# Loading the stacks of q and k as 24-row transfers instead of through a leading dimension of three

**Profiler page.** One profiled execution on the slowest core, in us unless ns is written; L12 is line 12 of the kernel. 1 busy time (PEld: TensorE's weight loads), 2 busy tenths in 40 slices (PEclk: granted clock), 3 DMA queues, 4 the chain that ended last, 5 costly groups with the idle time before them and its releaser, 6 DMA issues. The chain is left out here.

```text
span 1688.4 us, 22070 instructions
## 1 busy us (share of the span) xinstructions
PE 1105.1 (65%) x6496; PEld 772.2 (46%) x6496; DVE 894.7 (53%) x3414; ACT 840.8 (50%) x2110; POOL 171.3 (10%) x256
## 2 busy tenths in 40 slices
PE   1477586765688586673777869566477766767465
PEld 0255364443456355452454637434354644644243
DVE  2254554665663473673674455556467346258355
ACT  1436454554553563562663655544375365356353
POOL 3001000020120100011011100001002010000101
PEclk9979797886878778796787879777588787978777
DMA  4614101012402401102321510100241240010100
GB/s 162 205 75 147 55 1 49 27 32 86 130 23 94 132 1 38 38 1 66 118 66 48 156 43 9 40 29 17 76 145 34 84 129 13 36 40 1 36 6 4
DMA packets 104079, 105.13 MB, mean 62 GB/s; under 512 B 5272, under 2 KB 99728, under 8 KB 100112
## 3 DMA queue, kind: packets, MB, share of 16 engines
q1 hardware_dynamic: 103952, 103.61, 19.0%
HBM read 67.92 MB, written 35.66 MB: 61 GB/s over the span
## 5 line engine op out<-in xcount | busy, mean ns | idle before, releaser
L644 ACT ACTIVATE p_s<-sc_s,nmax 128x256 f32<-128x256 f32 (+1 forms) x768 | 326.4, 482 | 266.2 <-DVE nmax L1089 263.7
L1089 DVE CUSTOM_DVE_ANT_0 sc_s<-bank,mbias,nsc 128x256 f32<-128x256 f32 x512 | 223.5, 479 | 249.5 <-PE bank L819 241.6
L834 PE MATMUL bank<-idt,p_s 128*128 128x128 f32 x1408 | 283.9, 332 | 71.5 <-DVE nmax L1089 50.0
L819 PE MATMUL bank<-k_stack,q_stack 72*128 72x256 bf16 (+1 forms) x768 | 175.9, 326 | 196.8 <-issue 95.1
L834 PEld LDWEIGHTS bank<-idt,p_s 128*128 128x128 f32 x1408 | 200.9, 171 | 134.9 <-issue 87.5
L819 PEld LDWEIGHTS bank<-k_stack,q_stack 72*128 72x128 bf16 x768 | 84.2, 119 | 242.4 <-issue 207.9
L1233 DVE TENSOR_TENSOR hid<-hid,bank 128x1024 f32<-128x1024 f32 x64 | 78.1, 1221 | 165.4 <-PE bank L903 120.3
L1089 DVE CUSTOM_DVE_ANT_0 sc_s<-bank,rel 128x128 f32<-128x128 f32 (+1 forms) x256 | 80.5, 354 | 125.1 <-POOL rel L535 63.2
L911 PE MATMUL bank<-xT,w_s 128*128 128x256 f32 x512 | 141.1, 425 | 0.1
L636 ACT ACTIVATE pT<-bank 128x512 f32<-128x512 f32 (+1 forms) x192 | 107.5, 560 | 51.0 <-PE bank L834 48.8
L919 PE MATMUL bank<-hid,w_s 128*128 128x256 f32 x512 | 128.9, 397 | 6.0 <-DVE hid L1233 6.0
(11 more groups left out here) (153 smaller groups left out, 1521.8 us busy)
## 6 DMA issues: line engine op xcount, KB each, us to landing
g_dram<-g_out SPq DMA_DIRECT2D x64, 256.0 KB, 2.6
rel<-g_dram SPq DMA_DIRECT2D x32, 512.0 KB, 4.0
q_stack<-q_dram SPq DMA_DIRECT2D x24, 576.0 KB
k_stack<-k_dram SPq DMA_DIRECT2D x72, 192.0 KB
g_dram<-g_out SPq DMA_DIRECT2D x64, 128.0 KB, 2.2
rel<-g_dram SPq DMA_DIRECT2D x32, 256.0 KB, 2.8
q_dram<-q_parts SPq DMA_DIRECT2D x24, 192.0 KB, 2.1
k_dram<-k_parts SPq DMA_DIRECT2D x24, 192.0 KB, 2.6
```

The costliest lines, as they stand in the source:

```text
L644: t.done(act.activation(p_s[:, m % 3, lo:hi], sc_s[:, m % 3, lo:hi], ACT.Exp, bias=nmax[:, u, half:half + 1], scale=-1.0), exped)
L819: ins = pe.matmul(bank_[:, lo:hi], q_stack[:, b, u, P * half:P * (half + 1)], k_stack[:, b, u, 0:hi - lo], start=True, stop=True)
L834: ins = pe.transpose(bank_[:, to:to + P], p_s[:, e % 3, lo:lo + P], idt[:, :])
L1089: ins = v.tensor_tensor_reduce(sc_s[:, m % 3, lo:hi], score_bank(m)[:, lo:hi], add, scale, BIG, ALU.add, ALU.min, nmax[:, u, half:half + 1])
```

**Old kernel.**

| what | value |
|---|---|
| median of 3 runs | 1687.63 us (1684.52 to 1691.11) |
| span of the profiled execution | 1688.4 us |
| PE, VectorE, ScalarE, GpSimd busy | 65%, 53%, 50%, 10% |
| all DMA transfers on the queue, share of 16 engines | 19.0% |
| q_stack<-q_dram | 24 transfers of 576 KB |
| k_stack<-k_dram | 72 transfers of 192 KB |
| q_dram<-q_parts, k_dram<-k_parts | 24 each of 192 KB, median 2.1 and 2.6 us from issue to landing |
| score matmuls, L819 | 768, 175.9 us busy |

**Computes.**

```python
# three attentions for each batch element: L0 (relative positions), L1 self, L1 cross
q = (x @ Wq + bq).reshape(B, S, 16, 8).transpose(0, 2, 1, 3)
k = (ctx @ Wk + bk).reshape(B, S, 16, 8).transpose(0, 2, 1, 3)
scores = einsum('bhqd,bhkd->bhqk', q, k) / sqrt(8)        # L0 adds skew(q @ Er.T)
x = x + softmax(masked scores) @ v ...                    # then a mixture of 16 experts per layer
```

**Patch.** q_stack is filled by three transfers of 24 rows, each with the same 24 rows of q_dram. The rows of k_stack are put in another order, parts (0,1,2), (1,2,0), (2,0,1), so that each third is 24 neighbouring rows of k_dram; for that k_dram gets five slots, parts 0, 1, 2, 0, 1, filled by two transfers (of three parts and of two) instead of one. er_stack, loaded once, takes the same order. Each of the nine products is still there once. Semaphore counts follow.

```diff
+KSLOTS = 2 * PARTS - 1
...
-        q_dram, k_dram = (dram(n, (RUNS, PARTS, P, SEQ), BF16) for n in ("q_dram", "k_dram"))
+        q_dram = dram("q_dram", (RUNS, PARTS, P, SEQ), BF16)
+        k_dram = dram("k_dram", (RUNS, KSLOTS, P, SEQ), BF16)
...
-                    sp.dma_start(er_stack[DH * n:DH * n + DH, :], er_dram[n // PARTS]).then_inc(er_loaded, 16)
-
-            def save_parts(run, b, split, parts, to, saved):
-                sp.wait_ge(split, run + 1)
-                sp.dma_start(to[run].rearrange("j p t -> p j t"), parts[:, :, SEQ * b:SEQ * (b + 1)]).then_inc(saved, 16)
+                    part = (n % PARTS + n // PARTS) % PARTS
+                    sp.dma_start(er_stack[DH * n:DH * n + DH, :], er_dram[part]).then_inc(er_loaded, 16)
+
+            def save_q(run, b):
+                sp.wait_ge(q_split, run + 1)
+                sp.dma_start(q_dram[run].rearrange("j p t -> p j t"), q_parts[:, :, SEQ * b:SEQ * (b + 1)]).then_inc(q_saved, 16)
+
+            def save_k(run, b):
+
+                sp.wait_ge(k_split, run + 1)
+                for lo, parts in ((0, PARTS), (PARTS, PARTS - 1)):
+                    sp.dma_start(k_dram[run, lo:lo + parts].rearrange("j p t -> p j t"),
+                                 k_parts[:, 0:parts, SEQ * b:SEQ * (b + 1)]).then_inc(k_saved, 16)
+
+            def rows24(d, slots, run, first):
+
+                return bass.AP(tensor=d.tensor, offset=(run * slots + first) * P * SEQ,
+                               ap=[[HEADS * SEQ, PARTS * DH], [1, HEADS * SEQ]])
 
             def stack_q(run, b):
 
                 sp.wait_ge(q_saved, 16 * (run + 1))
-                src = bass.AP(tensor=q_dram.tensor, offset=run * PARTS * P * SEQ,
-                              ap=[[0, PARTS], [HEADS * SEQ, PARTS * DH], [1, HEADS * SEQ]])
-                sp.dma_start(q_stack[:, b], src).then_inc(q_stacked[run], 16)
+                for n in range(PARTS):
+                    sp.dma_start(q_stack[PARTS * DH * n:PARTS * DH * (n + 1), b],
+                                 rows24(q_dram, PARTS, run, 0)).then_inc(q_stacked[run], 16)
 
             def stack_k(run, b):
 
-                sp.wait_ge(k_saved, 16 * (run + 1))
-                for j in range(PARTS):
-                    src = bass.AP(tensor=k_dram.tensor, offset=(run * PARTS + j) * P * SEQ,
-                                  ap=[[0, PARTS], [HEADS * SEQ, DH], [1, HEADS * SEQ]])
-                    sp.dma_start(k_stack[PARTS * DH * j:PARTS * DH * (j + 1), b], src).then_inc(k_stacked[run], 16)
+                sp.wait_ge(k_saved, 32 * (run + 1))
+                for n in range(PARTS):
+                    sp.dma_start(k_stack[PARTS * DH * n:PARTS * DH * (n + 1), b],
+                                 rows24(k_dram, KSLOTS, run, n)).then_inc(k_stacked[run], 16)
...
-                pe.wait_ge(q_stacked[projection], 16)
+                pe.wait_ge(q_stacked[projection], 16 * PARTS)
```

More of the change, by code:

```diff
@@ L422, in stacks @@
             def stacks(run, b, a):
-                save_parts(run, b, q_split, q_parts, q_dram, q_saved)
+                save_q(run, b)
                 if a == 0:
                     stack_q(run, b)
-                save_parts(run, b, k_split, k_parts, k_dram, k_saved)
+                save_k(run, b)
                 if a:
@@ L614, in project @@
                     if run:
-                        act.wait_ge(saved, 16 * run)
+                        act.wait_ge(saved, (16, 32)[n] * run)
                     for dst in (cols_of(full, b), parts[:, 0, SEQ * b:SEQ * (b + 1)]):
```

**Effect.** The kernel now needs 11.0% less time.

| | before | after |
|---|---|---|
| median | 1686.89 us (4 runs) | 1503.01 us (4 runs, 1498.94 to 1507.52) |
| ratio, 95% interval | | 0.8904 [0.8878, 0.8929] |
| span of the profiled execution | 1688.4 us | 1501.8 us |
| busy PE, VectorE, ScalarE | 1105.1, 894.7, 840.8 us | 1081.1, 895.5, 839.7 us |
| share of 16 engines, main DMA queue | 19.0% | 25.3% |

The kernel became 184 us faster, inside the predicted range and 28 us above the predicted time.

A forecast was written before the change was run, and what follows sets the result against it. The landing of the stacks, on three DMA engines per transfer, was taken as the bound. Savings of 155 (score matmul waits), 30.3 (q_stack waits), about 10 (start) and about 20 (clock) sum to 215 us: 1475 us, range 1435 to 1525.

The forecast's parts named there:

- The waits ahead of the score matmuls: PE's 16 waits before line 819, 186.3 us together: each stacking shortens by about 10.5 us, counted as 155 us saved.
- the seven waits for q_stack alone: PE's waits for q_stack, 30.3 us together: claimed to vanish, as q_stack lands some 6 us sooner.
- once more engines carry a transfer, issuing is the limit: Landing of the stacks: six issues of 0.71 us plus about 2 for the last 192 KB, 6.5 us replacing 17.9.
- the start: Start of the run: claimed to gain about 10 us.
- the clock: PE after waits: granted clock is 0.50 for some ten microseconds; shorter gaps should keep more of it, about 20 us.
- A term that was too large: Wider save of k, five slots in two issues: claimed to give back about 0.7 us in each stacking.
- The other side: Landing of the stacks: rows' own rate limits, 17.9 us stay, 0.8 us added per stacking, 1707 us; chance of slower 0.02.

**Why the prediction was right in sign and range, and 28 us too low.**

**The main cause: each transfer got twelve DMA engines where it had three.** Before, the leading dimension of the source was a broadcast of three; the DMA share stood at 0.18 to 0.19 of 16 while the stacks landed, and 18 us passed from the first issue to the first score matmul. With 24 leading rows the share is 0.70 to 0.80 and it takes 8.8 us. The proof is a run that kept everything of the change (six transfers, no zero step, the new order of parts, the wider save) and only took the 24 rows in an interleaved order with a leading dimension of three: 1690.1 us, against 1688.9 for the old kernel beside it and 1503.0 for the changed one, at a share of 0.19 again. With eight in front it took 1532.4 us at a share of 0.50.

The share of 0.19, 0.50 and about 0.75 of 16 engines for a leading 3, 8 and 24 is what the Trainium skill states in DMA: Bandwidth & Descriptors, section "Why a DMA increments its semaphore by 16 and not by 1": the number of engines is the largest up to 16 that divides the slowest dimension of both sides, "as the instruction carries it"; with 24 partitions on the other side that is 3, 8 and 12. The traces agree. Versions with the 24 rows written as 3, 6 or 8 groups side by side built to the same program as the changed kernel and ran at 1503 to 1506 us.

**Where the forecast held.** That PE's waits for the stacks were bare idle time, so that cutting them cuts the span: right. The waits ahead of the score matmuls fell from 186.3 to 55.9 us, by 130.4, and the seven waits for q_stack alone, 30.3 us, vanished. The first score matmul of the run starts at 45.8 us instead of 57.5, 11.7 sooner, forecast as about 10. PE was busy 24.0 us less for the same matmuls, forecast as about 20: after the old idle of 11.7 us the granted clock stayed at 0.50 (1.2 GHz) for about ten microseconds, while after the new one of 2.6 us it averaged 0.66 in the next ten, in part at 2.4 GHz. These four add up to 196 us, and the spans differ by 186.6; so some 10 us of them did not reach the end, part of it in new waits (PE for VectorE ahead of the transposes, 50.0 to 57.1 us).

**The step that failed: "once more engines carry a transfer, issuing is the limit".** It took the issues at their old 0.71 us, six making 4.3 us, and 2 us for the last 192 KB (the saves that it took this from had medians of 2.1 and 2.6), in all 6.5 us; measured were 8.8. The issues in fact became shorter, 0.37 us each, so that the last one ended 2.5 us after the first began. The movement itself was the limit: the last stacking landed 6.2 us after its last issue. Three engines moved 80 GB/s, 27 each; eight 164, 20.5 each; twelve at most 184 while the last stacking landed, 15 each. For issuing to be the limit, the six transfers, 1.18 MB, would have had to move in about the 4.3 us of the issues: 274 GB/s, or 23 from each of twelve. So at the stacking measured above PE's wait shortened by 9.1 us and not by 10.5 (17.9 less 6.5 and less the 0.7 for the save, rounded); over the 16 waits it was 8.2 on average, four of them, of 3.5 to 9.5 us, being gone whole. At one stacking a single issue to q_stack took 2.0 us; what held back the others is not traced. In all, the waits ahead of the score matmuls fell by 130 us and not by 155. These 25 us, and the 10 that did not reach the end, less some 6 by which the start and the clock gave more than forecast, make the 28 us by which the forecast was too low.

**A term that was too large.** The forecast gave back 0.7 us in each stacking, 11 us over the 16 waits, for saving five slots of k in two transfers. With three slots saved in one, and the loads to k_stack all reading these, the kernel took 1500.4 us against 1503.0, a difference within the spread of either. In the last stacking the save took 2.50 us from its first issue to its landing, where the narrow one took 2.04: the second transfer is issued while the first lands, and costs little more than its issue.

**The other side.** A limit in the rows' own rate would have kept the 18 us. There is a ceiling of that kind, at 160 to 190 GB/s, but it lies well above what three engines move. It is not that engines slow each other whenever many work: at a share of 0.92, near fifteen engines, they moved 341 GB/s, 23 each, while weights went to 128 partitions. The loads of the stacks differ from that one in writing 24 partitions each and in leaving an engine 8, 3 or 2 rows of a transfer when 3, 8 or 12 engines share it. Which of these sets the ceiling was not tried and stays open.

**What to carry to other kernels.**

Read the DMA share of a stretch in which one transfer runs alone: a small multiple of 1/16 says how many engines carry it, and a leading dimension of three behind it is the first thing to change. It can be worth a detour (here more bytes saved and rows put in another order) whenever engines stand idle for the landing. In the sum, do not multiply the rate of a few engines up to many without a row that shows it for such a transfer: here four times the engines gave 2.3 times the rate. And look at an experiment's trace before its time: the same rows written as groups side by side built to the very kernel that they should have differed from.

**What the runs showed of the hardware that was not expected.**

- The issue of a load of 192 KB to a stack took 0.65 to 0.69 us (medians) on three or eight engines, with three dimensions in its source, and 0.36 us on twelve, with two. The third dimension by itself is not shown to be the reason: the save of q (128 partitions x 3 parts x 256 tokens, also 192 KB) is issued in 0.36 us.
- The rate of one DMA engine for rows of 8 KB from DRAM into 24 partitions was 27, 20.5 and 15 GB/s with 3, 8 and 12 engines at work, while it was 23 GB/s with near fifteen at work on a load into 128 partitions and saves beside it.
- A broadcast of the source (zero step) costs nothing by itself: 80 GB/s with it and 82 without, on three engines each.
